# Earlier first instructions, a reordered first load, and three pieces of side work moved in a fused graph and expert kernel

**Profile.** One profiled execution on the slowest core, in us unless ns is written; L12 is line 12 of the kernel. 1 busy time (PEld: TensorE's weight loads), 2 busy tenths in 40 slices (PEclk: granted clock), 3 DMA queues, 4 the chain that ended last, 5 costly groups with the idle time before them and its releaser, 6 DMA issues.

```text
span 483.7 us, 6133 instructions
## 1 busy us (share of the span) xinstructions
PE 427.7 (88%) x1768; PEld 247.7 (51%) x1768; DVE 333.4 (69%) x719; ACT 233.4 (48%) x377; POOL 63.8 (13%) x112
## 2 busy tenths in 40 slices
PE   3678798998989999999989999999988889899996
PEld 1533454454646654545534343444444446668785
DVE  0997999989576742325873888696767946775574
ACT  4998999887995523013243022233123026544331
POOL 5000000000110000000000000100420412464433
PEclk9769999999999999998999999999999999999999
DMA  8898700000001000000000001360100012023142
GB/s 283 237 335 315 294 0 0 1 0 1 3 0 57 1 1 1 0 0 2 1 1 0 1 0 33 108 201 22 41 22 0 30 48 64 28 59 86 49 131 63
DMA packets 25356, 30.45 MB, mean 63 GB/s; under 512 B 3266, under 2 KB 19855, under 8 KB 25319
## 3 DMA queue, kind: packets, MB, share of 16 engines
q1 hardware_dynamic: 22711, 26.56, 17.0%
q0 software_dynamic: 1568, 2.92, 1.7%
q10 hardware_dynamic: 1040, 0.52, 0.4%
HBM read 19.73 MB, written 10.26 MB: 62 GB/s over the span
## 4 chain that ended last, share of the span: by engine, by line
PE 48%; DVE 26%; ACT 11%; issue 10%; POOL 3%; DMA 1%; SPq 0%; DVEq 0%; POOLq 0%; ACTq 0%
PE bank L1371 8%; PE bank L1185 5%; DVE pr_ring L2141 4%; PE bank L1450 4%; PE bank L1434 3%; PE bank L1435 3%; DVE t_units L1584 3%; PE bank L1319 2%; PE bank L1144 2%; PE bank L1265 2%; DVE y_units L1578 2%; PE bank L1360 2%; ACT hr_ring L824 2%; PE bank L1441 2%; PE bank L1266 2%
## 5 line engine op out<-in xcount | busy, mean ns | idle before, releaser
L1371 PE MATMUL bank<-pr_ring,hW 128*128 128x512 f32 (+3 forms) x198 | 93.8, 558 | 9.2 <-DVE pr_ring L2141 8.2
L2141 DVE SCALAR_TENSOR_TENSOR pr_ring<-adjT,regR,bank 128x512 f32<-128x512 f32 (+3 forms) x99 | 63.9, 680 | 27.5 <-PE bank L1360 26.1
L1371 PEld LDWEIGHTS bank<-pr_ring,hW 128*128 128x128 f32 (+1 forms) x198 | 33.4, 190 | 42.6 <-DVE pr_ring L2141 28.4
L1144 PE MATMUL bank<-hr_ring,W2s 128*128 128x512 f32 (+1 forms) x96 | 43.9, 544 | 0.0
L1945 DVE TENSOR_TENSOR hr_ring<-hr_ring,bank 128x512 f32<-128x512 f32 (+1 forms) x48 | 29.5, 619 | 16.2 <-ACT hr_ring L824 9.5
L1033 PE MATMUL bank<-y_units,msg 128*128 128x512 f32 (+3 forms) x66 | 30.4, 584 | 11.0 <-DVE y_units L1599 10.9
L999 PE MATMUL bank<-zhi,W1hi 128*128 128x512 f32 (+1 forms) x48 | 32.4, 675 | 1.8 <-ACT hr_ring L824 1.6
L824 ACT ACTIVATE hr_ring<-bank,b1c 128x512 f32<-128x512 f32 (+1 forms) x48 | 30.0, 626 | 7.2 <-PE bank L1001 7.2
L603 POOL DMA_INDIRECT xg<-rowx,slot x22 | 22.2, 1008 | 65.3 <-DVE slot L1702 58.7
L609 POOL DMA_INDIRECT yg<-pr_ring,goes x23 | 22.1, 960 | 42.3 <-DVE pr_ring L2170 41.4
L2181 DVE TENSOR_TENSOR hbuf<-hbuf,bank 128x341 f32<-128x341 f32 x30 | 15.2, 507 | 16.0 <-PE bank L1435 13.9
(11 more groups left out here) (351 smaller groups left out, 859.0 us busy)
## 6 DMA issues: line engine op xcount, KB each, us to landing
xg<-zeros SPq DMA_DIRECT2D x1, 6110.0 KB
wall<-in_w SPq DMA_DIRECT2D x2, 1364.0 KB
adjT<-in_adjT SPq DMA_DIRECT2D x1, 2560.0 KB
xblk<-xg SPq DMA_DIRECT2D x30, 65.0 KB, 1.8
adjT<-in_adjT SPq DMA_DIRECT2D x1, 1650.0 KB
adjT<-in_adjT SPq DMA_DIRECT2D x3, 512.0 KB, 5.9
adjT<-in_adjT SPq DMA_DIRECT2D x1, 1024.0 KB
W1f<-in_W SPq DMA_DIRECT2D x1, 1024.0 KB, 12.4
```

The costliest lines, as they stand in the source:

```text
L1144: nc.tensor.matmul(B_Y0[:, 0:w], W2s[:, e, m, :], hr_ring[:, q % RING0, 0:w], start=False, stop=(e == E - 1 and m == M0 - 1)).then_inc(s[" ...
L1371: nc.tensor.matmul(B_ACC[:, 0:w], hW[0:r, j, k * P:(k + 1) * P], ring[0:r, 0:w], start=(k == 0 and j == 0), stop=(k == K - 1 and j == T - ...
L2141: nc.vector.scalar_tensor_tensor(out=pr_ring[0:r, 4 + p % R_RING, 0:w], in0=adjT[0:r, j, cols(c)], scalar=g_col[0:r, j, k:k + 1], in1=B_F[ ...
```

**Timings so far.**

| what | value |
|---|---|
| median of 3 runs | 486.14 us (484.26 to 486.72) |
| profiled execution | 485.43 us, span 483.7 us |
| TensorE busy | 427.7 us, 88% |
| VectorE busy | 333.4 us, 69% |
| ScalarE busy | 233.4 us, 48% |
| GpSimd busy | 63.8 us, 13% |
| chain that ended last | TensorE 48%, VectorE 26%, ScalarE 11%, issue 10% |
| load of xT | issued at 0.80 us, 677.0 KB, 3.8 us to landing |
| loads of adjacency's first pieces | first issued at 2.11 us, 3 x 512.0 KB, median 5.9 us to landing |

**Task.**

```
# x: (1354, 128), adj: (1354, 1354), float32
x = x + where(adj < 1, exp(-(1/adj - 1)**2 / 0.5), 0) @ (LN(x) @ W + B)      # layer 0, graph
x = x + sum over the top 2 of 8 experts of gate * (relu(z@W1 + b1) @ W2 + b2)  # z = LN(x), all experts computed
h = LN(x)                                                                     # layer 1, graph, 3 heads
node = GRU_node(mean over heads of (softmax(masked scores) * adj') @ (h@W_k), h)
edge = GRU_edge(adj' @ h, h)                                                  # adj' = adj without its diagonal
x = x + diag(adj) * (edge + node)                                             # this is x3
x = x + sum over the top 2 of 8 experts of gate * ((silu(z@w1) * (z@w3)) @ w2) # z = LN(x3), gathered tokens
```

**Patch.** ScalarE, TensorE and VectorE wait at the start for `const_raw` (the plain memsets and iotas) instead of all constants, where that is enough; TensorE waits for the full set only ahead of the first `sums`, VectorE behind its first steps. The 128x1408 memset of `zeros` moves from the head of GpSimd's list to its end. The load of adjacency's first two row tiles is issued ahead of x. ScalarE runs square, log and exp of unit 0 without other work between them, and the orders of units 1 and 2 shift. The filler ahead of the sixth unit is dropped. The negative sums of tiles 8, 9 and 10 move from network tiles 30, 31 and 33 to 33, 34 and 36. The turns of x3's first two chunks move from expert blocks 9 and 10 to the seam, into banks of their own, in place of ten fillers.

```diff
@@ -114,8 +114,8 @@
     16: [("ln", 15), ("inv", 15)], 17: [("sq", 16), ("ln", 16), ("inv", 16)], 18: [("arg", 14), ("exp", 14)], 19: [("arg", 15), ("exp", 15), ("sq", 17)],
     20: [("ln", 17), ("inv", 17)], 21: [("center", 2, 0), ("arg", 16), ("exp", 16)], 22: [("var", 2, 0), ("arg", 17), ("exp", 17)],
     23: [("neg", 0), ("neg", 1)], 24: [("neg", 2)], 25: [("neg", 3), ("neg", 4)], 26: [("center", 1, 2)], 27: [("neg", 5)],
-    28: [("var", 1, 2), ("neg", 6)], 29: [("neg", 7)], 30: [("neg", 8)], 31: [("rank", 2), ("neg", 9)], 32: [("htok", 0)],
-    33: [("hw", 0), ("neg", 10)], 34: [("hw", 1)], 35: [("hw", 2)], 36: [("hw", 3)], 37: [("center", 2, 1)], 38: [("var", 2, 1)], 39: [("htok", 1)],
+    28: [("var", 1, 2), ("neg", 6)], 29: [("neg", 7)], 31: [("rank", 2)], 32: [("htok", 0)],
+    33: [("hw", 0), ("neg", 8)], 34: [("hw", 1), ("neg", 9)], 35: [("hw", 2)], 36: [("hw", 3), ("neg", 10)], 37: [("center", 2, 1)], 38: [("var", 2, 1)], 39: [("htok", 1)],
     41: [("hw", 4)], 43: [("hw", 5)], 45: [("hw", 6)], 46: [("hw", 7)]}
 DVE0 = {
     0: [("cut", 6), ("mult", 7)], 1: [("step", 7), ("sign", 8)], 2: [("mult", 8), ("cut", 7)], 3: [("step", 8), ("sign", 9)],
@@ -158,12 +158,12 @@
     ("factor", 2), ("support", 0), ("gates", 1, 0), ("part", 2, 0), ("turned", 5), ("part", 2, 1), ("new", 1, 0), ("part", 2, 2), ("table",),
     ("turned", 6), ("turned", 7), ("turned", 8), ("center", 3, 0), ("var", 3, 0), ("ztok", 0), ("rank", 3), ("support", 1), ("table", "tanh"),
     ("gates", 1, 1), ("new", 1, 1), ("table",), ("center", 3, 1), ("var", 3, 1), ("ztok", 1), ("rank", 4)]
-PRE_ACT = [("support", 2), ("gates", 1, 2), ("new", 1, 2)]
+PRE_ACT = [("support", 2), ("gates", 1, 2), ("xtok", 0), ("xtok", 1), ("new", 1, 2)]
 PE1A = {2: [("mean", 3, 2)], 3: [("var", 3, 2)], 5: [("logits", 5)]}
-PE1B = {6: [("prefix", 2)], 7: [("ztok", 2)], 9: [("xtok", 0)], 10: [("xtok", 1)], 11: [("xtok", 2)]}
+PE1B = {6: [("prefix", 2)], 7: [("ztok", 2)], 11: [("xtok", 2)]}
 ACT1A = {3: [("table",)], 6: [("table", "tanh")]}
 ACT1B = {2: [("center", 3, 2)], 3: [("var", 3, 2), ("table", "silu")], 6: [("rank", 5), ("table", "silu")], 7: [("ztok", 2)],
-         9: [("xtok", 0)], 10: [("xtok", 1)], 11: [("xtok", 2)]}
+         11: [("xtok", 2)]}
 DVE1A = {0: [("blend", 1, 2), ("add", 1, 2)]}
 DVE1B = {2: [("center", 3, 2)], 3: [("scale", 3, 2)], 4: [("spans",)], 5: [("scores", 5), ("ranks", 5), ("picks", 5)], 6: [("weights", 5)], 7: [("slots", 5)],
          8: [("order",)], 9: [("list", 1)]}
@@ -361,6 +361,8 @@
 
         def token_bank(name, c):
 
+            if name == "xtok" and c < C - 1:
+                return (B_H3[0], B_H1[0])[c]
             return B_TOK if (name, c) in (("htok", 0), ("htok", 1)) else B_SIDE
 
         def ln_buffers(l, c):
@@ -430,20 +432,24 @@
                              adjT_d[0:full, cols(c)].rearrange("(t p) n -> p t n", p=P)).then_inc(s[f"adjT_in{c}"], 16)
                 sp.dma_start(adjT[0:N - full, T - 1, cols(c)], adjT_d[full:N, cols(c)]).then_inc(s[f"adjT_in{c}"], 16)
 
-            def adjT_first():
-                for i in range(3):
+            def adjT_first(pieces):
+                for i in pieces:
                     sp.dma_start(adjT[:, 2 * i:2 * i + 2, cols(0)],
                                  adjT_d[2 * i * P:2 * (i + 1) * P, cols(0)].rearrange("(t p) n -> p t n", p=P)
                                  ).then_inc(s[f"adjT_first{i}"], 16)
+
+            def adjT_rest():
                 full = (T - 1) * P
                 sp.dma_start(adjT[:, 6:T - 1, cols(0)],
                              adjT_d[6 * P:full, cols(0)].rearrange("(t p) n -> p t n", p=P)).then_inc(s["adjT_in0"], 16)
                 sp.dma_start(adjT[0:N - full, T - 1, cols(0)], adjT_d[full:N, cols(0)]).then_inc(s["adjT_in0"], 16)
 
+            adjT_first([0])
             sp.dma_start(xT[:, :], xT_d).then_inc(s["x_in"], 16)
             sp.dma_start(Wl0[:, :], W_d).then_inc(s["wts0_in"], 16)
             sp.dma_start(rowW[0:1, 0:P], B_d).then_inc(s["wts0_in"], 16)
-            adjT_first()
+            adjT_first([1, 2])
+            adjT_rest()
             sp.dma_start(gate_bias[:, 0, :], bg_d.to_broadcast([P, E])).then_inc(s["gate_in"], 16)
             sp.dma_start(gate_bias[:, 1, :], bias_d.to_broadcast([P, E])).then_inc(s["gate_in"], 16)
             sp.dma_start(W1f[:, :, :], W1_d.rearrange("e c h -> c e h")).then_inc(s["W1_in"], 16)
@@ -516,7 +522,6 @@
 
         @block.gpsimd
         def _(pool):
-            pool.memset(zeros[:, :], 0.0).then_inc(s["zpad_set"], 1)
             raw = [(ident[:, :], 0.0), (sel6[:, :], 0.0), (sel16f[:, :], 0.0), (tri[:, :, :], 1.0), (one[:, :], 1.0), (zero[:, :], 0.0),
                    (meanw[:, :], 1.0 / P), (eps[:, :], 1.0e-5), (above[:, :], ABOVE), (tiny[:, :], 1.0e-19)]
             for ap, value in raw:
@@ -554,6 +559,7 @@
             pool.tensor_tensor(bucket_col[:, 0:1], bucket_col[:, 1:2], bucket_col[:, 0:1], ALU.subtract).then_inc(s["bins_set"], 1)
             pool.tensor_copy(sel6b[:, :], sel6[:, :]).then_inc(s["const_set"], 1)
             pool.memset(b2x[:, :], 0.0).then_inc(s["pad_zero"], 1)
+            pool.memset(zeros[:, :], 0.0).then_inc(s["zpad_set"], 1)
             pool.tensor_scalar(floor[:, :, :], tri[:, :, :], -1.0e-37, None, ALU.mult).then_inc(s["floor_set"], 1)
             pool.tensor_copy(GT0[:, :, :].rearrange("p i n -> p (i n)"), zero[:, 0:1].to_broadcast([P, 2 * CW])).then_inc(s["pad_zero"], 1)
 
@@ -637,6 +643,7 @@
             pool.tensor_tensor(answer[:, 0:OWN, :], answer[:, 0:OWN, :], picked_y[:, 1, 0:OWN, :], ALU.add).then_inc(s["summed"], 1)
 
         CONSTS = 2 + 2 + PARTS + 2
+        RAW = 12
 
 
         @block.scalar
@@ -761,24 +768,24 @@
                 nc.scalar.activation(rstd[:, 2, :], rstd[:, 1, :], ACT.Square).then_inc(s["rows_act"], 1)
 
             act.preload_act_table_set("natural_log_exp_and_others")
-            act.wait_ge(s["const_set"], CONSTS)
+            act.wait_ge(s["const_raw"], RAW)
             rec_square(0)
+            rec_log(0)
+            rec_first(0)
+            rec_square(1)
             square_first(0)
-            rec_log(0)
+            rec_log(1)
             square_first(1)
-            rec_first(0)
+            rec_first(1)
             square_first(2)
-            rec_square(1)
             act.wait_ge(s["wc0_ps"], 1)
             nc.scalar.mul(Wc[:, :], B_SIDE[:, 0:P], -0.5).then_inc(s["wc0_set"], 1)
-            rec_log(1)
             nc.scalar.copy(Bb[:, :], B_SIDE[:, P:2 * P]).then_inc(s["wc0_set"], 1)
-            rec_first(1)
             rec_square(2)
+            rec_log(2)
             rows_log()
-            rec_log(2)
+            rec_first(2)
             rows_y0()
-            rec_first(2)
             rows_y2()
             argument(0)
             rec_square(3)
@@ -1090,8 +1097,8 @@
                 elif kind == "v":
                     score_weights()
 
-            pe.wait_ge(s["const_set"], CONSTS)
-            pe.wait_ge(s["zpad_set"], 4)
+            pe.wait_ge(s["const_raw"], RAW)
+            pe.wait_ge(s["zpad_set"], 3)
             pe.wait_ge(s["x_in"], 16)
             for c in range(C):
                 nc.tensor.matmul(B_CENTER[c][:, 0:width(c)], cmat[:, :], xT[:, cols(c)], start=True, stop=True).then_inc(s["center_ps"], 1)
@@ -1118,9 +1125,10 @@
                 for _ in range(n):
                     nc.tensor.matmul(B_IDLE[:, :], identb[:, :], identb[:, 0:1].to_broadcast([P, CW]), start=True, stop=True)
 
+            pe.wait_ge(s["const_set"], CONSTS)
             for g in range(UNITS_C):
                 sums(g)
-                if g < UNITS_C - 1:
+                if g < UNITS_C - 2:
                     keep(4)
             side(("mean", 1, 0))
             keep(4)
@@ -1428,6 +1436,8 @@
             def up(b, base):
                 at(pe, "xt_set", b + 1)
                 at(pe, "m_set", b if b < ALONE else b - 1)
+                if b == 0:
+                    at(pe, "xtok_set", C - 1)
                 if b == ALONE:
                     at(pe, "gru_a", 2 * C)
                 x = xturned[:, b % 4, :]
@@ -1468,7 +1478,8 @@
 
                 pe.wait_ge(s["tables_in"], 48 + 80)
                 last_gates()
-                keep(10)
+                gat_side(("xtok", 0))
+                gat_side(("xtok", 1))
                 pe.wait_ge(s["list_set"], 1)
                 bases = {}
                 for b in range(2):
@@ -1882,10 +1893,10 @@
                                                          in1=Bb[0:r, :], op0=ALU.mult, op1=ALU.add)
                 ins.then_inc(s["msg_set"], 1)
 
+            newton(0)
+            newton_sign(1)
             dve.wait_ge(s["const_set"], CONSTS)
             nc.vector.tensor_copy(sel16[:, :], sel16f[:, :]).then_inc(s["sel16_set"], 1)
-            newton(0)
-            newton_sign(1)
             newton_product(1)
             newton_step(1)
             rows_step(0)
```

**Effect.** Run time stayed within half a per cent, down by 0.34%.

Twenty runs of each kernel: 484.35 us after, 485.49 us before (medians), a ratio of 0.9966 with a 95% interval of 0.9951 to 0.9981. The change takes off about 1.65 us (0.9 to 2.4), and 5.8 us had been forecast; the time lies above the stated range. The profiled execution took 482.63 us (span 480.8 us) and is quicker than the median by 1.7 us. A gain in us is one less the ratio, times the median of the kernel before.

A forecast was written before the change was run, and what follows sets the result against it. It took the start's waits, then VectorE, to bound the kernel, ScalarE for a stretch of the first feed-forward network, TensorE in expert blocks; 3.0 + 0.9 + 0.7 + 1.2 = 5.8 us off 486.1, predicted 480.6 us, range 478.4 to 483.8.

The forecast's parts named there:

- The start, 3.0 us: Kernel start: ScalarE's unit 0 begins 3 us earlier, its last row square falls near 16.6 us; 3.0 us off.
- The fillers ahead of the sixth unit, 0.9 us: Ahead of the last unit, where TensorE runs back to back: four fillers go, 0.9 us off.
- The negative sums, 0.7 us: First feed-forward network: three 1.5 us passes leave ScalarE's full stretch, half comes back among short tiles; 0.7 us net off.
- The turns at the seam, 1.2 us: Seam before expert blocks: turning two x3 chunks costs nothing; eight transposes and two copies leave the blocks, 1.2 us off.
- the strongest way to the other side: Late x makes messages and row statistics hold VectorE, moved sums delay ReLUs 0.6 us each: gains cancel, 487.5 us.

**Why the prediction was wrong.**

The forecast was that the change takes 5.8 us off: 3.0 (start) + 0.9 (fillers ahead of the sixth unit) + 0.7 (negative sums) + 1.2 (turns of x3 at the seam, where GpSimd sends tokens and the first expert block waits for them). By this sum the time is 480.3 us; 480.6 was named. The measured ratio of 0.9966 is 1.65 us. Main cause: the change also dropped the ten filler matmuls that had kept TensorE at work while it waited for the sent tokens, the granted clock fell to half ahead of the first expert block, and the seam cost 1.5 us where it should have given 1.2. The moved sums are the second cause: 0.5 us lost where 0.7 was to be gained. The kernel before with these fillers taken out and nothing else took 488.29 us beside 486.34 (ratio 1.0055, 1.0025 to 1.0085).

- **The start, 3.0 us: right, and a little small.** Waiting for the plain memsets and loading adjacency's first piece ahead of x moved ScalarE's first square from 7.30 to 4.75 us, and its casts of W1, at the end of the alone units, from 41.28 to 37.51, 3.8 us. With the start alone (and the sixth unit's fillers gone) the kernel took 482.51 us beside 485.82, 3.2 us off (1.9 to 4.5).
- **The fillers ahead of the sixth unit, 0.9 us: over-sized.** TensorE's sum did end 0.86 us sooner on top of the 3.8, and x's first update moved by 4.6 us. But ScalarE runs in order, and its square of the first LayerNorm stood behind the casts and the steps of the seventh unit, and began without a wait for TensorE (it had waited 0.46 us before); so at the first router products 4.1 us was left, and the fillers were worth 0.3 us. Together the two terms, 3.9 us, were right.
- **The negative sums, 0.7 us: wrong in sign.** I took a full ScalarE (22.87 of 23 us) for the one that set the pace, and three sums as leaving that stretch; the third had run behind it, at 148.03 us. Over the same work in the kernel after ScalarE was busy 20.80 of 23 us, and the first head product came no earlier relative to the rest: 94.22 us behind the first router products before, 94.16 after. In both kernels it waited for VectorE's cast of the gates, which stands behind the gate chain, a gate multiply and a mask. Before, and then after:

```profile
146.64 0.92 PE L1071 MATMUL bank<-wcat,zT 128*128 128x390 f32 x2 [0.29 <-DVE GT L1804]
...
142.47 0.92 PE L1078 MATMUL bank<-wcat,zT 128*128 128x390 f32 x2 [0.83 <-DVE GT L1815]
```

  The other half, that the short tiles would be held up by 0.6 us per moved sum, I had put down as a part of the risk, and it came in full, once: from the mean to the variance matmul of the next LayerNorm 3.33 us instead of 2.76. There the last moved sum holds up a ReLU, VectorE's multiply waits for that, and its step of the LayerNorm stands behind the multiply. The multiply after, and then before, where it had no wait:

```profile
152.04 0.50 DVE L1956 TENSOR_TENSOR hr_ring<-hr_ring,bank 128x330 f32<-128x330 f32 x1 [0.48 <-ACT hr_ring L831]
...
155.65 0.49 DVE L1945 TENSOR_TENSOR hr_ring<-hr_ring,bank 128x330 f32<-128x330 f32 x1
```

  With only the sums put back it was 2.76 us again. Net, 0.5 us lost instead of 0.7 gained.
- **The turns at the seam, 1.2 us: wrong twice.** "Costs nothing, since TensorE waits anyway" looked at the wait as free time, and left out what the ten fillers did in it. TensorE was busy 0.30 of the 2 us ahead of the fall, and the stretch from the first to the last up matmul (the expert blocks' first products) grew from 76.28 to 77.82 us. With eight fillers put behind the turns it was 76.22. In one trace of three with turns and no fillers the clock did not fall, and it was 76.23. And the eight transposes taken out of the blocks gave 0.0 us: the same stretch with the turns in the blocks and the fillers at the seam is 76.21. Counting TensorE's busy time as the gain failed, since VectorE's work on the second block list paces those blocks; a block started 0.44 us earlier and had lost it two blocks on.

By the traces the sum is 4.1 - 0.5 - 1.5 = 2.1 us, inside the measured 0.9 to 2.4. What I named as the strongest way to the other side, x landing late and the moved sums delaying the short tiles, had the sums in it, but not the clock, and x's later landing held up nothing: TensorE began at 6.49 us instead of 7.32.

The Trainium skill bears on the seam: "TensorE: Matmul & The Clock Gate", in the section on the clock gate under "What's actually happening", has the array's clock cut to half once the engine has been idle. The traces agree in kind, with 1.50 us against 0.84 for the same matmuls, though TensorE had not stood wholly idle here: it was busy 0.30 of the 2 us ahead of the fall.

What stays open: the timed gain of the start alone (3.2 us) is under the 4.1 us that its trace shows at the first router products. Falls of the clock further on (below) are of that size: in its own trace one at 142 to 146 us took 1.67 us. That fall stands in three of the six traces with the new start and in neither of the two with the old one, so it may be that the start itself brings it about; no run tested this. How often the seam's clock falls without fillers isn't settled either: it did in three of four traces.

**What to carry to other kernels.**

Before a filler is replaced by useful work, compare how long each keeps TensorE busy in the wait: 1.04 us of turns did not stand in for 2.34 us of fillers in two traces of three. An engine that is full for 23 us isn't yet the one that sets the pace; look at what ended the wait of the next matmul on the chain before its load is moved. Where two kernels are compared by windows, set the windows to the same work and not to the same time. And work taken out of a loop is worth its time only in rounds whose waits end on that engine.

**What the runs showed of the hardware.**

- The granted clock falls at more places than the fillers guard, and in other places from one execution to the next. Beside the start, traces of this study have it at 0.50 around 50 to 58 us, at 142 to 146, at 200 to 208 or at 214 to 221. At 142 to 146 a fall cost 1.7 us (9.82 us instead of 8.15 from head product to mean matmul); around 50 to 58 none that the marks show (from router to head products 94.13 to 94.23 us in the traces with it, 94.16 and 94.22 in the kernels after and before, which had none). From the variance matmul to the first send it is 221.31 us in the two traces without a fall there, 221.97 to 222.11 in the four with one at 214 to 221, and 222.95 and 223.00 in the two with one at 200 to 208: 0.7 and 1.7 us. The profile of the kernel after had no fall between 30 and 388 us, which is a part of why it was quicker than its median.
- At the end, two of VectorE's small steps stand still while GpSimd adds the answer. In the trace with the sums put back:

```profile
469.10 2.35 POOL L641 TENSOR_TENSOR answer<-x3tok,picked_y 128x1024 f32<-128x1024 f32 x1 [1.83 <-DMA picked_y<-yg]
469.11 2.36 DVE L2168 TENSOR_TENSOR own<-xblk,own 128x1 f32<-128x1 f32 x1
...
471.50 2.58 DVE L2169 TENSOR_SCALAR joiner<-place_id,own 128x384 f32<-128x384 f32 x1
471.53 2.34 POOL L643 TENSOR_TENSOR answer<-answer,picked_y 128x1024 f32<-128x1024 f32 x1
...
474.56 0.54 PE L1451 MATMUL bank<-ident,hbuf 128*114 128x128 f32 x3 [2.44 <-DVE hbuf L2192]
```

  In the kernel after, where the last step came just ahead of the add, the two took 0.16 and 0.42 us:

```profile
469.41 0.16 DVE L2168 TENSOR_TENSOR own<-xblk,own 128x1 f32<-128x1 f32 x1
469.60 0.42 DVE L2169 TENSOR_SCALAR joiner<-place_id,own 128x384 f32<-128x384 f32 x1
469.97 2.36 POOL L641 TENSOR_TENSOR answer<-x3tok,picked_y 128x1024 f32<-128x1024 f32 x1 [2.17 <-DMA picked_y<-yg]
```

  The last join stood 8.21 us behind the last up matmul in the first case and 5.38 in the second: some tenths of a microsecond in when a transfer lands decide over 2 us at the end. Not every step is held: VectorE's add of a PSUM bank to `hbuf` took 0.51 us at 470.85 us in the kernel after, in the middle of GpSimd's add. The Trainium skill, in "SBUF — State Buffer" under "SBUF: two separate sides", has VectorE and GpSimd share a pair of ports that one of them holds for a whole instruction; the two steps that took as long as the whole add agree with that.
